# Context with the tile's rows on the partitions, turned by a fourth DMA transpose per tile, and the state's update moved behind the scores

**Trace summary.** One profiled execution on the slowest core, in us unless ns is written; L12 is line 12 of the kernel. 1 busy time (PEld: TensorE's weight loads), 2 busy tenths in 40 slices (PEclk: granted clock), 3 DMA queues, 4 the chain that ended last, 5 costly groups with the idle time before them and its releaser, 6 DMA issues.

```text
span 673.6 us, 14353 instructions; the slowest of 8 cores (663.5 to 673.6 us)
## 1 busy us (share of the span) xinstructions
PE 634.6 (94%) x4832; PEld 310.8 (46%) x4832; DVE 438.0 (65%) x820; ACT 272.0 (40%) x629; POOL 52.9 (8%) x79
## 2 busy tenths in 40 slices
PE   3927997999999999999999999999999999999997
PEld 1303443545455445554454455545445554454553
DVE  6127776766666666676767666676676676766565
ACT  3301434435434454443444444434454443444430
POOL 6032020010000000000000000000000000000000
PEclk9958998999999999999999999999999999999999
DMA  9979979576765556757655666554655765555434
GB/s 196 227 204 160 122 114 208 133 108 125 179 114 154 107 128 127 138 108 126 124 113 116 141 126 127 128 119 98 129 124 128 137 129 111 119 102 95 106 83 110
DMA packets 118278, 88.26 MB, mean 131 GB/s; under 512 B 100544, under 2 KB 100544, under 8 KB 118208
## 3 DMA queue, kind: packets, MB, share of 16 engines
q1 hardware_dynamic: 106800, 58.22, 39.4%
q0 software_dynamic: 11408, 29.14, 26.0%
HBM read 55.12 MB, written 16.78 MB: 107 GB/s over the span
## 4 chain that ended last, share of the span: by engine, by line
PE 82%; DMA 7%; DVE 5%; ACT 2%; issue 2%; POOL 2%; ACTq 0%; DVEq 0%; SPq 0%; POOLq 0%
PE pB L340 56%; PE pB L352 16%; DMA outt<-wfT 6%; PE pB L387 3%; PE pB L367 3%; PE pB L394 2%; DVE ssq L685 1%; PE pS L403 1%; PE pB L299 1%; DVE qh L698 1%; DVE ssk L685 1%; PE pB L332 1%; ACT sq L520 1%; POOL Wv L895 1%; POOL outt L900 0%
## 5 line engine op out<-in xcount | busy, mean ns | idle before, releaser
L352 PE MATMUL pB<-Wo,ctxT 128*128 128x512 bf16 x512 | 115.7, 379 | 1.1 <-ACT ctxT L542 0.9
L340 PE MATMUL pB<-Wq,xnT 128*128 128x512 bf16 x488 | 114.7, 380 | 0.0
L340 PE MATMUL pB<-Wk,xnT 128*128 128x512 bf16 x488 | 110.3, 380 | 0.0
L340 PE MATMUL pB<-Wv,xnT 128*128 128x512 bf16 x472 | 108.3, 383 | 0.2 <-DVE kh L698 0.2
L340 PE MATMUL pB<-Wf,xnT 128*128 128x512 bf16 x472 | 106.7, 379 | 0.0
L520 ACT ACTIVATE sq<-pB 128x512 f32<-128x512 f32 x126 | 74.6, 597 | 59.1 <-PE pB L340 55.9
L731 DVE TENSOR_TENSOR sT<-pB,mask 128x512 bf16<-128x512 f32 x128 | 79.2, 681 | 0.8 <-PE pB L367 0.3
L352 PEld LDWEIGHTS pB<-Wo,ctxT 128*128 128x128 bf16 x512 | 49.8, 98 | 61.1 <-issue 1.7
L685 DVE TENSOR_REDUCE ssq<-sq 128x8 f32<-128x512 f32 x64 | 43.4, 684 | 46.7 <-ACT sq L520 46.7
L340 PEld LDWEIGHTS pB<-Wv,xnT 128*128 128x128 bf16 x472 | 46.5, 99 | 57.1 <-issue 2.6
L340 PEld LDWEIGHTS pB<-Wf,xnT 128*128 128x128 bf16 x472 | 45.7, 98 | 54.6
(11 more groups left out here) (84 smaller groups left out, 557.7 us busy)
## 6 DMA issues: line engine op xcount, KB each, us to landing
xf<-x SPq DMA_DIRECT2D x32, 512.0 KB, 4.3
outt<-x POOLq DMA_DIRECT2D x31, 512.0 KB, 6.3
out<-outt SPq DMA_DIRECT2D x31, 512.0 KB, 2.9
outt<-wfT POOLq DMA_DIRECT2D x8, 512.0 KB, 34.6
Wv<-wv POOLq DMA_DIRECT2D x8, 256.0 KB, 13.3
Wk<-wk POOLq DMA_DIRECT2D x8, 256.0 KB, 16.5
Wq<-wq POOLq DMA_DIRECT2D x8, 256.0 KB, 24.3
Wo<-wo POOLq DMA_DIRECT2D x8, 256.0 KB, 10.2
```

Of the source, the lines that this page charges most:

```text
L340: ins = pe.matmul(b, slot(xnT, t, XTS, di * 128, di * 128 + 128), W[:, di * D + j * 512:di * D + j * 512 + 512], start=(di == 0), stop=(di ...
L352: ins = pe.matmul(b, slot(ctxT, t, CS, p * 128, p * 128 + 128), Wo[:, p * D + j * 512:p * D + j * 512 + 512], start=(p == 0), stop=(p == P ...
```

**Starting point.**

| | before |
|---|---|
| median of 3 runs | 674.02 us |
| the profiled execution's own time | 675.27 us |
| its span on the slowest core (core 3) | 673.6 us |
| spans of the eight cores | 663.5 to 673.6 us |
| TensorE matmul busy | 634.6 us (94%) |
| TensorE weight load busy | 310.8 us (46%) |
| VectorE busy | 438.0 us (65%) |
| ScalarE busy | 272.0 us (40%) |
| hardware DMA queue, share of 16 engines | 39.4% |
| software DMA queue, share of 16 engines | 26.0% |
| TensorE share of the chain that ended last | 82% |
| DMA share of that chain | 7% |

**Task.**

```python
xn = _layernorm(x)
q = _l2norm((xn @ Wq).reshape(B, L, H, Dh)); k = _l2norm((xn @ Wk).reshape(B, L, H, Dh))
v = (xn @ Wv).reshape(B, L, H, Dh)
beta = sigmoid(xn @ Wb + bb)
scores = einsum('blhd,bthd->bhlt', q, k) * beta.transpose(0, 2, 1)[:, :, None, :]
scores = scores * tril(ones((L, L)))
attn = einsum('bhlt,bthe->blhe', scores, v).reshape(B, L, D) @ Wo
ffn = clip((xn @ where(weights >= 0, 1, -1).T) * scale + bias, -100, 100)
out = x + attn + ffn
```

**Modification.** The context of every tile but the last is computed with the tile's 128 rows on the partitions. qT and the masked scores are now the stationary operands, and Spad and vt the moving ones: per pair of heads one matmul of 128 columns on the state and two of 64 columns on the scores, in place of two and two of 128 columns on half the array's columns. ScalarE copies the result as bf16 into the first half of sT, whose scores have been used by then, and SyncE turns it into ctxT with a DMA transpose. The output projection waits for that transpose, and so does VectorE before it masks the next scores into sT. The last tile keeps the old form, as `context_turned`. The state's update, which stood behind the context, stands behind the scores, and ScalarE's copy of the state moves ahead of the copy of the context; in the steady part it also moves ahead of the first square of the queries. The new transpose is issued between those of the keys and of the queries (for the second tile of a ramp round: behind the loads).

```diff
--- before.py
+++ after.py
@@ -206,6 +206,7 @@
     xnT_landed = [new_sem(f"xnT_landed{i}") for i in range(XTS)]
     kT_landed = [new_sem(f"kT_landed{i}") for i in range(KS)]
     qT_landed = [new_sem(f"qT_landed{i}") for i in range(KS)]
+    ctxT_landed = [new_sem(f"ctxT_landed{i}") for i in range(CS)]
     wk_landed = [new_sem(f"wk_landed{i}") for i in range(NT)]
     wq_landed = [new_sem(f"wq_landed{i}") for i in range(NT)]
     wv_landed = [new_sem(f"wv_landed{i}") for i in range(NT)]
@@ -345,7 +346,10 @@
         def mix(t):
             for j in range(2):
                 b = claim(("w", t, j))
-                pe.wait_ge(frees["ctx_ev"], 2 * t + 2)
+                if t == LAST:
+                    pe.wait_ge(frees["ctx_ev"], 2 * t + 2)
+                else:
+                    pe.wait_ge(ctxT_landed[t % CS], turns(t, CS))
                 for p in range(PAIRS):
                     if t == 0 and j == 0:
                         pe.wait_ge(wo_landed[p], 16)
@@ -369,12 +373,50 @@
                         if i == 3:
                             ins.then_inc(bank_full, 1)
 
+        def state(t):
+
+            if last_in_batch(t):
+                return
+            pe.wait_ge(frees["v_ev"], 2 * t + 2)
+            pe.wait_ge(state_zero, t // CH + 1)
+            if t % CH > 0:
+                pe.wait_ge(spad_ev, t - t // CH)
+            for p in range(PAIRS):
+                for h01 in range(2):
+                    rows = slice(64 * h01, 64 * h01 + 64)
+                    c0 = (t % KS) * D + p * 128 + 64 * h01
+                    ins = pe.matmul(pS[rows, 64 * p:64 * p + 64], kh[:, c0:c0 + 64], vt[:, c0:c0 + 64],
+                                    start=False, stop=True, skip_group_check=True)
+            ins.then_inc(state_full, 1)
+
         def context(t):
+
             first = t % CH == 0
             pe.wait_ge(frees["v_ev"], 2 * t + 2)
-            pe.wait_ge(state_zero, t // CH + 1)
             if not first:
                 pe.wait_ge(spad_ev, t - t // CH)
+            for half in range(2):
+                into = claim(("c", t, half))
+                pe.wait_ge(frees["masked"], 4 * t + 2 * half + 2)
+                for i in range(4):
+                    p = 4 * half + i
+                    if not first:
+                        s0 = ((t - 1) % 2) * D + p * 128
+                        c0 = (t % KS) * D + p * 128
+                        pe.matmul(into[:, i * 128:(i + 1) * 128], qT[:, c0:c0 + 128], Spad[:, s0:s0 + 128],
+                                  start=True, stop=True)
+                    for h01 in range(2):
+                        v0 = (t % KS) * D + p * 128 + 64 * h01
+                        s0 = half * D + h01 * 512 + i * 128
+                        o0 = i * 128 + 64 * h01
+                        ins = pe.matmul(into[:, o0:o0 + 64], sT[:, s0:s0 + 128], vt[:, v0:v0 + 64],
+                                        start=first, stop=True, skip_group_check=True)
+                ins.then_inc(bank_full, 1)
+
+        def context_turned(t):
+
+            pe.wait_ge(frees["v_ev"], 2 * t + 2)
+            pe.wait_ge(spad_ev, t - t // CH)
             for half in range(2):
                 into = claim(("c", t, half))
                 pe.wait_ge(frees["masked"], 4 * t + 2 * half + 2)
@@ -384,25 +426,15 @@
                         rows = slice(64 * h01, 64 * h01 + 64)
                         v0 = (t % KS) * D + p * 128 + 64 * h01
                         s0 = half * D + h01 * 512 + i * 128
-                        ins = pe.matmul(into[rows, i * 128:(i + 1) * 128], vt[:, v0:v0 + 64],
-                                        sT[:, s0:s0 + 128], start=True, stop=first)
-                    if not first:
-                        for h01 in range(2):
-                            rows = slice(64 * h01, 64 * h01 + 64)
-                            s0 = ((t - 1) % 2) * D + p * 128 + 64 * h01
-                            c0 = (t % KS) * D + p * 128
-                            ins = pe.matmul(into[rows, i * 128:(i + 1) * 128], Spad[:, s0:s0 + 64],
-                                            qT[:, c0:c0 + 128], start=False, stop=True)
+                        pe.matmul(into[rows, i * 128:(i + 1) * 128], vt[:, v0:v0 + 64],
+                                  sT[:, s0:s0 + 128], start=True, stop=False)
+                    for h01 in range(2):
+                        rows = slice(64 * h01, 64 * h01 + 64)
+                        s0 = ((t - 1) % 2) * D + p * 128 + 64 * h01
+                        c0 = (t % KS) * D + p * 128
+                        ins = pe.matmul(into[rows, i * 128:(i + 1) * 128], Spad[:, s0:s0 + 64],
+                                        qT[:, c0:c0 + 128], start=False, stop=True)
                 ins.then_inc(bank_full, 1)
-            if last_in_batch(t):
-                return
-            for p in range(PAIRS):
-                for h01 in range(2):
-                    rows = slice(64 * h01, 64 * h01 + 64)
-                    c0 = (t % KS) * D + p * 128 + 64 * h01
-                    ins = pe.matmul(pS[rows, 64 * p:64 * p + 64], kh[:, c0:c0 + 64], vt[:, c0:c0 + 64],
-                                    start=False, stop=True, skip_group_check=True)
-            ins.then_inc(state_full, 1)
 
         pe.wait_ge(ident_done, 1)
         turn_x(0)
@@ -432,6 +464,7 @@
         project("q", Wq, t, 0)
         project("q", Wq, t, 1)
         scores(0)
+        state(0)
         project("v", Wv, t, 0)
         project("v", Wv, t, 1)
         context(0)
@@ -442,6 +475,7 @@
             a, b = attended(t, NTL)
             beta_logits(t)
             scores(a)
+            state(a)
             project("k", Wk, t, 0)
             project("k", Wk, t, 1)
             project("q", Wq, t, 0)
@@ -450,6 +484,7 @@
             project("v", Wv, t, 0)
             project("v", Wv, t, 1)
             scores(b)
+            state(b)
             mix(a)
             context(b)
             project("y", Wf, t, 0)
@@ -458,6 +493,7 @@
         for t in range(LEAD + 4, NTL):
             beta_logits(t)
             scores(t - 1)
+            state(t - 1)
             project("k", Wk, t, 0)
             project("k", Wk, t, 1)
             project("q", Wq, t, 0)
@@ -474,7 +510,7 @@
         scores(LAST)
         project("y", Wf, LAST, 0)
         project("y", Wf, LAST, 1)
-        context(LAST)
+        context_turned(LAST)
         mix(LAST)
 
     def act_program(act):
@@ -539,7 +575,11 @@
         def ctx_evac(t, half):
             key = ("c", t, half)
             act.wait_ge(bank_full, fill[key] + 1)
-            act.copy(slot(ctxT, t, CS, half * 512, half * 512 + 512), bank(key)).then_inc(frees["ctx_ev"], 1)
+            if t == LAST:
+                dst = slot(ctxT, t, CS, half * 512, half * 512 + 512)
+            else:
+                dst = sT[:, half * 512:half * 512 + 512]
+            act.copy(dst, bank(key)).then_inc(frees["ctx_ev"], 1)
 
         def spad_evac(t):
             if last_in_batch(t):
@@ -592,11 +632,11 @@
         square(("q", t, 1), n + 3)
         n += 4
         rq_of(t)
+        spad_evac(0)
         v_evac(t, 0)
         v_evac(t, 1)
         ctx_evac(0, 0)
         ctx_evac(0, 1)
-        spad_evac(0)
         rstd_of(t + 2)
         normalise(t + 2)
         for t in range(LEAD + 1, LEAD + 4):
@@ -605,10 +645,10 @@
             square(("k", t, 0), n)
             square(("k", t, 1), n + 1)
             rk_of(t)
+            spad_evac(a)
             square(("q", t, 0), n + 2)
             ctx_evac(a, 0)
             ctx_evac(a, 1)
-            spad_evac(a)
             square(("q", t, 1), n + 3)
             n += 4
             rq_of(t)
@@ -616,18 +656,18 @@
             v_evac(t, 1)
             rstd_of(t + 2)
             normalise(t + 2)
+            spad_evac(b)
             ctx_evac(b, 0)
             ctx_evac(b, 1)
-            spad_evac(b)
         for t in range(LEAD + 4, NTL):
             beta_of(t, (t % LEAD) * H, (t % LEAD + 1) * H)
             square(("k", t, 0), n)
             square(("k", t, 1), n + 1)
             rk_of(t)
+            spad_evac(t - 1)
             square(("q", t, 0), n + 2)
             ctx_evac(t - 1, 0)
             ctx_evac(t - 1, 1)
-            spad_evac(t - 1)
             square(("q", t, 1), n + 3)
             n += 4
             rq_of(t)
@@ -728,6 +768,7 @@
                 v.wait_ge(bank_full, fill[key] + 1)
                 if i == 0 and t > 0:
                     v.wait_ge(bank_full, fill[("c", t - 1, 1)] + 1)
+                    v.wait_ge(ctxT_landed[(t - 1) % CS], turns(t - 1, CS))
                 v.tensor_tensor(sT[:, i * 512:(i + 1) * 512].rearrange("p (a c) -> p a c", c=TL),
                                 bank(key).rearrange("p (a c) -> p a c", c=TL),
                                 mask[:, :].unsqueeze(1).broadcast_to([128, 4, TL]),
@@ -941,6 +982,13 @@
             sp.dma_start_transpose(slot(qT, t, KS).rearrange("p (a c) -> p a c", c=TL),
```

(16 more changed lines are left out.)

**Outcome.** The kernel now needs 9.9% more time.

The changed kernel takes 738.47 us (median of 4 runs, 737.73 to 739.46) against 673.28 us before: the ratio is 1.0989, with a 95% interval of 1.0959 to 1.1019. It is slower by about 65 us. Ratios here, and in the experiments, leave out executions in which some cores ran at a lower granted clock throughout; a median counts them all.

The account below looks back on a forecast made before the run. TensorE's matmuls were taken to bound the steady part; 674 − 5 (context) + 5 (queue) + 8 (ramp) + 2 (last tiles) = 684 us, taken as 681 because the steady slack may hold, range 668 to 698.

Parts of the forecast that it names:

- the ramp's term: Ramp, tiles 4 to 7: 3.5 us of FFN projection against 1.1 + 3.1 us and delayed queries; 1.2 us at seven places, +8 us.
- 0.7 us of slack: Steady part: the turned context lands near 425.4, the output projection starts at 426.16, leaving 0.7 us.
- a busy queue: Steady part: four transposes in a row, over 3 us each, could use up the slack; 0.2 us a tile, +5 us.
- The last tiles: Before the last tiles: a wait of some 2 us, +2 us in the sum.
- The gain: Context on TensorE: full-width streaming takes 0.88 us against 1.01, pauses go; 0.2 us less per tile over 27 tiles, −5 us.
- A second pause that the forecast hoped for: TensorE, per tile: perhaps another pause gone, as the state's update now stands beside the scores; counted within the 0.2 us.
- the moved copy delays the keys: Steady part: with the state's 1.18 us evacuation ahead of the query square, the keys' transpose goes out near 421.1, not 419.79.
- delayed queries: Ramp: named beside 1.1 + 3.1 us as standing against the 3.5 us FFN projection; no size of their own.
- The other side: Whole kernel: queue and slack hold, removed pauses worth 0.4 us a tile, 674 − 11 + 4 = 667 us; faster by over 2%: 0.04.

**Why the prediction was wrong.**

**The main cause.** The change puts a DMA transpose into the chain between the context and the output projection, and in the rounds that do two tiles' attention (the ramp) too little work stands between the two to cover it. VectorE waits for the same landing before it masks the second tile's scores. With the old form up to tile 6 alone the kernel went from 738.5 to 694.7 us, so 44 of the 65 us belong to seven tiles. With the transpose issued but waited for by nobody (the context then stays unturned, at the same size) it took 678.3 us, so 60 us are waiting and not traffic or arithmetic. In TensorE's own time the idle stretches ahead of the output projection on that landing, 46.1 us, and the projection's growth from 115.7 to 134.2 us, mostly at half clock, make 64.6 us, against 63.3 us that the span grew.

What a ramp round waits for, the traces show more closely than TensorE's idle time does. Without any transpose of the context round 6 took 26.47 us from one transpose of the keys to the next. Three things lengthened it, each read as a distance in the trace (slowest core, us):

| round 6 | the change | second transpose ahead of xn's and the load | dummy matmuls in the waits |
|---|---|---|---|
| VectorE's masks start later behind its scaling of the queries, as the first transpose must have landed | 3.45 | 3.42 | 3.49 |
| from the second context's copy to its projection, longer by the second transpose | 7.89 | 5.08 | 7.98 |
| the second projection at a lower clock | 2.61 | 1.69 | 0.01 |
| sum | 13.95 | 10.19 | 11.48 |
| measured above 26.47 | 13.93 | 10.17 | 11.45 |

Between the start of the masks and the second context's copy stood 7.54 us of VectorE's and ScalarE's work in all four kernels. The first projection, and what it cost, is not in the sum. No run took one of the two waits away alone, nor gave the copied context a buffer of its own in place of sT.

**The direction was right and the size was not.** 681 us was forecast, in a range of 668 to 698, for a kernel that takes 738.5. The step that failed is the ramp's term: "about 1.2 us at each of seven places, +8 us". It measured 44 us, over 6 us a place. The mechanism was in part the one named, a landing that the work in between does not cover; its size was off for four reasons.

- *The landing.* The term took 3.1 us from issue to landing, the median of the keys' transposes. In the ramp the first context's landed after 4.9 us and the second one's after 7.8 us, behind the transpose of xn and a 512 KB load. Moved ahead of those two it landed after 5.0 us, and the kernel took 727.8 us. Why 4.9 and 5.0 and not 3.1 stays open: it is not the place right behind the keys' transpose, from which a context's transpose of the steady part landed after 3.4 us.
- *The second reader.* The term compared the landing with what TensorE does before the output projection. It had no line for VectorE, which may not mask the second tile's scores into sT before the first landing. That put ScalarE's copy of the second tile's context, and with it the second transpose, 3.5 us later.
- *The issue.* The term started the clock at the end of the context's copy. For the first context of a round SyncE first waits for the keys: the copy into sT had ended 2.9 us before the transpose went out (170.47 against 173.33).
- *The clock.* The term had no line for what idle time does to TensorE. After waits of 2.9 and 6.2 us most of each projection ran at 1.2 GHz, and 16 matmuls took 6.0 to 6.2 us in place of 3.6. The Trainium skill, "TensorE: Matmul & The Clock Gate", section "HAM oscillation — how this bites in real kernels", describes waits for DMA that bring the clock down and make the next matmuls pay; the trace agrees, at 0.83 mean granted clock in rounds 6 and 7. With dummy matmuls in the waits the clock stayed up and the ratio to before fell from 1.099 to 1.084, some 10 us. That is less than the 18.5 us by which the projection's busy time had grown, because only the second projection of a round was on the path: whether the first took 6.0 or 3.6 us, the second transpose went out 8.83 us after the first had landed, behind VectorE's masks.

**The steady part: right mechanism, too small a price.** The forecast left 0.7 us of slack and put 0.2 us a tile, 5 us, on a busy queue. Rounds took 460.9 us where they had taken 447.4, +13.5 us, and the end another 3. The slack was used up by tenths. In a round that misses by 0.07 us the keys' transpose went out 3.87 us after the start of the 40 matmuls ahead of the projection, where 3.7 was forecast; the context's followed 1.4 us later and not 1.2, landed after 3.4 and not 3.1, and the matmuls themselves took 8.63 us and not 8.74. With the old form up to tile 6 the misses lay between 0.07 and 1.8 us, and even the shortest costs 0.23 us. Issued ahead of the keys' transpose, where its input is ready, the context's made the steady part wait no more: 675.6 us against 694.7.

**The last tiles.** 2 us were put on the wait ahead of them. In the kernel with the old form up to tile 6 that wait was 4.2 us, and another order of two issues brought it to 1.1.

**The gain: −5 us forecast, +3 us measured.** Without the turn but with all else of the change the kernel took 677.4 us. A steady round gained 0.08 us and not 0.2: the context fell from 1.01 to 0.91 us, but the 0.12 us of pause that it lost came back in the state's update, 0.37 us against 0.25. A second pause that the forecast hoped for was the restart behind the context, 0.1 us. Against those 2 us stand the ramp rounds, 1.3 us longer each, because the state's copy now precedes the queries' first square on ScalarE. That the moved copy delays the keys was in the forecast, and delayed queries were named there without a price of their own; that they hold up the second scores of a ramp round by 1.06 us was not.

**The other side.** The way in which it would come out faster, 667 us, needed a queue that holds and pauses worth 0.4 us a tile. Neither was there: even without the turn a steady round gained only 0.08 us.

**What to carry to other kernels.**

Price a new DMA in a chain at every place where it stands, the ramp and the end too, from what is issued ahead of it on its queue and from when its issuer is free to issue it; the median of the others is near a lower bound. List every engine that waits for its landing: here VectorE's masks shared a buffer with the transpose's source, and that wait, not the first projection's, was on the path. Where a round covers the latency in the steady part, look at the rounds that do not: here seven of 31 tiles lost 44 of 65 us. Before such a transfer is dropped, issue it at the moment its input is ready and not at its place in the program: the same steady part cost 19 us or nothing, by the order of two lines.

**What the runs showed of the hardware.**

- A transpose of 128 x 1024 bf16 from SBUF to SBUF landed 3.1 us after its issue at the least, with a median of 3.6 in the changed kernel. In the ramp it took 4.9 right behind another one, 5.0 with nothing issued by SyncE for 11 us before it and a 512 KB load issued by GpSimd 1.9 us before, and 7.8 behind another one and a 512 KB load; right behind another one in the steady part it took 3.4.
- The Trainium skill, "DMA: Bandwidth & Descriptors", section "Anatomy of one DMA — SWDGE (gpsimd) path", gives a fixed cost of about 2.0 us and bytes over 436 GB/s, which for 256 KB is an estimate of 2.6 us. It is stated for another path than this one. The shortest landing here, 3.1 us, is above it, and the landings of 4.9 and 7.8 us in the ramp are two to three times it.
- Sixteen matmuls of 512 columns that follow their predecessors without a wait take 3.45 us in the chain at full clock. After waits of 0.07 and of 0.37 us they took 3.61 us, so either wait cost 0.16 us beside itself.
- One transpose more per tile, with nobody waiting for it, moved the time by 1 us in 677, with the DMA engines busy for 0.67 of the steady part.
